# Second batch's steps set closer behind its convolution, with its expert table built in five parts among the tiles

## What was changed

Three things move; no arithmetic is added or taken out. For chunks 2 and 3 the steps from `stats4` to `gates` come in closer slots: 15 slots (23 to 37) where 26 were used (26 to 51), with two of the four up-projections in one slot. The places of the second batch are cut into five parts, one in each of the slots 46 to 50, and the comparison with 2048 columns becomes two of 1024. The second batch's table comes at slot 51, and SECOND_TABLE, from which its gathers may start, goes from slot 64 to 52. The slots of the tiles stay as they are. In the diff the old body of `places` is left out; it is the same operations in the same order, in one piece.

```diff
--- before.py
+++ after.py
@@ -1068,9 +1068,21 @@
       "x2": 15, "stats2": 17, "rstd2": 19, "norm2": 20, "spiral": 22, "prev": 24, "stats4": 26, "rstd4": 28,
       "norm4": 29, "turn2": 31, "h2t": 32, "up": 33, "down": 37, "x3": 40, "stats5": 41, "rstd5": 43, "norm5": 44,
       "turn3": 46, "xmt": 47, "logits": 48, "top": 49, "gap": 50, "gates": 51}
+CLOSE = {"stats4": 23, "rstd4": 24, "norm4": 25, "turn2": 26, "h2t": 26, "down": 29, "x3": 31, "stats5": 31, "rstd5": 32,
+         "norm5": 33, "turn3": 34, "xmt": 34, "logits": 35, "top": 36, "gap": 36, "gates": 37}
 TILES = 2 * SLOT_TILES
 TILES_FROM = START[1] + AT["gates"] + 5
-SECOND_TABLE = START[CH - 1] + AT["gates"] + 4
+
+
+def step_slot(c, k):
+
+
+    at = {AT[name]: close for name, close in CLOSE.items()}
+    at.update({AT["up"] + m: 27 + m // 2 for m in range(4)})
+    return START[c] + (at.get(k, k) if c >= 2 else k)
+
+
+SECOND_TABLE = step_slot(CH - 1, AT["gates"]) + 6
 
 
 def slot_of(n):
@@ -1206,12 +1218,16 @@
 
     def chunks_at(slot):
 
-        return [(c, slot - START[c]) for c in range(CH) if START[c] + FIRST[c] <= slot <= START[c] + AT["gates"]]
-
-    def half_at(slot, after):
-
-
-        return [h for h in range(2) if slot == START[2 * h + 1] + AT["gates"] + (after, 1 + 2 * after)[h]]
+        return [(c, k) for c in range(CH) for k in range(FIRST[c], AT["gates"] + 1) if slot == step_slot(c, k)]
+
+    def places_at(slot):
+
+        return [(h, part) for h in range(2) for part in range(5)
+                if slot == step_slot(2 * h + 1, AT["gates"]) + h * part]
+
+    def table_at(slot):
+
+        return [h for h in range(2) if slot == step_slot(2 * h + 1, AT["gates"]) + 1 + 4 * h]
 
     def tile_at_slot(slot):
 
@@ -1530,9 +1546,10 @@
                 tile_up(n)
             for c, k in chunks_at(slot):
                 step(c, k)
-            for h in half_at(slot, 0):
-                ranks(h)
-            for h in half_at(slot, 1):
+            for h, part in places_at(slot):
+                if part == 0:
+                    ranks(h)
+            for h in table_at(slot):
                 who(h)
             for n in tile_at_slot(slot):
                 tile_down(n)
@@ -1649,57 +1666,64 @@
                 own.mark(V.tensor_scalar(RW[:, 4 * c:4 * c + 4], EX[c][:], -0.5, 0.5, ALU.mult, ALU.add))
                 V.tensor_scalar(EW[:, 4 * c:4 * c + 4], EX[c][:], 0.5, 0.5, ALU.mult, ALU.add).then_inc(s["weights"], 1)
 
-        def places(h):
-
-
-            dve.wait_ge(s["ranks"], h + 1)
+        def places(h, part):
+
+
             ranks = RANK[h][:, 0:NE * HALF].rearrange("p (n e) -> p n e", e=NE)
             count = RANK[h][:, NE * HALF:NE * HALF + NE]
             tiles, cum, base, ones = TL[:, h, :], CUM[:, h, :], BASE[:, h, :], OH[:, h, :]
...
+            if part == 0:
+                dve.wait_ge(s["ranks"], h + 1)
+                own.mark(V.tensor_scalar(tiles, count, 1.0 / 128, 127.0 / 256, ALU.mult, ALU.add))
+                own.settle()
+                own.mark(V.tensor_scalar(tiles, tiles, ROUND, ROUND, ALU.add, ALU.subtract))
+                own.settle()
+                own.mark(V.tensor_tensor_scan(cum, ones, tiles, 0.0, ALU.mult, ALU.add))
+                own.settle()
+                own.mark(V.tensor_tensor(base, cum, tiles, ALU.subtract))
+                own.settle()
+                own.mark(V.scalar_tensor_tensor(POSE[:], base.rearrange("p (o e) -> p o e", o=1).to_broadcast([128, HALF, NE]),
+                                                128.0, ranks, ALU.mult, ALU.add))
+                own.settle()
+                for n, eq in enumerate((E1, E2)):
+                    own.mark(V.tensor_tensor(PQ[:, n], eq[:, HALF * h:HALF * h + HALF, :], POSE[:], ALU.mult))
+                own.settle()
+                own.mark(V.tensor_reduce(PF[:], PQ[:], AX.X, ALU.add))
+                own.settle()
+            if part == 1:
+                own.mark(V.tensor_scalar(TILE[:], place, 1.0 / 128, -127.0 / 256, ALU.mult, ALU.add))
+                own.settle()
+                own.mark(V.tensor_scalar(TILE[:], TILE[:], ROUND, ROUND, ALU.add, ALU.subtract))
+                own.settle()
+                own.mark(V.scalar_tensor_tensor(LANE[:], TILE[:], -128.0, place, ALU.mult, ALU.add))
+                if h:
+                    dve.wait_ge(s["table"], h)
+                own.mark(V.tensor_tensor(IN_TILE[:], repeated(t["numbers"][:, 0:SLOT_TILES]), spread(TILE[:], SLOT_TILES),
+                                         ALU.is_equal))
+                own.settle()
+                own.mark(V.tensor_scalar(WHO[:, :, 0, :], IN_TILE[:], t["lane"][:, 0:1], None, ALU.mult))
+                for n in range(2):
+                    own.mark(V.tensor_tensor(WHO[:, :, n + 1, :], IN_TILE[:],
+                                             spread(t["numbers"][:, 160 + 16 * n:176 + 16 * n], SLOT_TILES), ALU.mult))
+            if part in (2, 3):
+                at = slice(HALF * (part - 2), HALF * (part - 2) + HALF)
+                own.mark(V.tensor_tensor(IN_LANE[:, at, :], repeated(t["numbers"][:, 32:160])[:, at, :],
+                                         spread(LANE[:], 128)[:, at, :], ALU.is_equal))
+            if part == 3:
+                own.settle()
+                V.memset(HOLD[:], 0.0).then_inc(s["one_hots"], 1)
+            if part == 4:
+                own.mark(V.tensor_tensor(CMP[:], cum.rearrange("p (o e) -> p o e", o=1).to_broadcast([128, SLOT_TILES, NE]),
+                                         t["numbers"][:, 0:SLOT_TILES].rearrange("p (n o) -> p n o", o=1)
+                                         .to_broadcast([128, SLOT_TILES, NE]), ALU.is_le))
+                own.settle()
+                own.mark(V.tensor_reduce(TEF[:], CMP[:], AX.X, ALU.add))
+                own.settle()
+                own.mark(V.tensor_scalar(TEF[:], TEF[:], float(NE - 1), None, ALU.min))
+                own.settle()
+                V.tensor_copy(TE[h][:], TEF[:]).then_inc(s["te"], 1)
+                dve.wait_ge(s["te"], h + 1)
 
         def repeated(row):
             return row.rearrange("p (o c) -> p o c", o=1).to_broadcast([128, 2 * HALF, row.shape[1]])
@@ -1753,9 +1777,9 @@
                 tile_hidden(n)
             for c, k in chunks_at(slot):
                 step(c, k)
-            for h in half_at(slot, 0):
-                places(h)
-            for h in half_at(slot, 1):
+            for h, part in places_at(slot):
+                places(h, part)
+            for h in table_at(slot):
                 who(h)
             for n in tile_at_slot(slot):
                 tile_result(n)
```

More of the change, by code:

```diff
@@ L1658, in places @@
             tiles, cum, base, ones = TL[:, h, :], CUM[:, h, :], BASE[:, h, :], OH[:, h, :]
[L1659 to L1673, removed]
@@ L1674, in places @@
-            own.settle()
-            place = PF[:].rearrange("p n i -> p (n i)")
[L1676 to L1699, removed]
@@ L1700, in places @@
-            own.settle()
-            V.tensor_copy(TE[h][:], TEF[:]).then_inc(s["te"], 1)
-            dve.wait_ge(s["te"], h + 1)
+            place = PF[:].rearrange("p n i -> p (n i)")
+            if part == 0:
[16 more added lines that the diff above has]
+                own.settle()
```

## The program it belongs to

```python
x = x + attention(layernorm(x))          # [2, 1024, 128], 16 heads of 8, relative position bias
x = x + gated_ffn(layernorm(x))          # r * (relu(k)^2 @ W_v), with the row before mixed in
a = layernorm(x) * ln_w + ln_b
y = spiral_conv(a) + layernorm(x)        # the "convolution" of the change
h = layernorm(y)
x = x + y + silu(h @ w1 + b1) @ w2 + b2
xf = layernorm(x)                        # the tokens of the experts, 2 x 1024 rows
scores = softmax(xf @ gate_w.T)          # 8 experts
weights, chosen = top_k(scores, 2)
weights = weights / weights.sum(-1)
for e in range(8):                       # every row takes its two experts only
    y[chosen == e] = (silu(xf @ w1[e].T) * (xf @ w3[e].T)) @ w2[e].T
x = x + (y * weights).sum(of the two)
```

## Where the time went without the edit

| what | value |
|---|---|
| median of 3 executions | 668.11 us (664.5 to 669.16) |
| profiled execution | 663.5 us, span 661.6 us |
| busy share of the span | TensorE 85%, VectorE 77%, ScalarE 62%, GpSimd 25% |
| 505 to 520 us | TensorE busy 14.65 of 15.00 us, granted clock 0.91 |
| 540 to 560 us | TensorE busy 18.34 of 20.00 us, granted clock 1.00 |
| 560 to 577 us | TensorE busy 11.72 of 17.00 us, granted clock 0.97 |
| 577 to 600 us | TensorE busy 23.00 of 23.00 us, granted clock 0.95 |
| 600 to 620 us | TensorE busy 15.87 of 20.00 us, granted clock 1.00 |
| 620 to 645 us | TensorE busy 25.00 of 25.00 us, 155 matmuls, granted clock 1.00 |
| matmuls of the tiles by line | L1496 x184, L1509 x138, L1514 x46, L1524 x276 (46 tiles, 14 each) |

### Profiler output for the unedited kernel

One profiled execution on the slowest core, in us unless ns is written; L12 is line 12 of the kernel. 1 busy time (PEld: TensorE's weight loads), 2 busy tenths in 40 slices (PEclk: granted clock), 3 DMA queues, 4 the chain that ended last, 5 costly groups with the idle time before them and its releaser, 6 DMA issues. The chain is left out here.

```text
span 661.6 us, 15135 instructions
## 1 busy us (share of the span) xinstructions
PE 564.0 (85%) x5332; PEld 257.8 (39%) x5332; DVE 507.8 (77%) x1669; ACT 410.2 (62%) x730; POOL 162.4 (25%) x204
## 2 busy tenths in 40 slices
PE   5578999999999898989998999969706999699891
PEld 2311322332223222222332233537603777577670
DVE  6669699999999899999999997488496134734433
ACT  3330688888888788888887897542625435244340
POOL 4050400111001101110000001012117438377761
PEclk9865699999999899999999999989956999999996
DMA  4520412221134224422211301000101102113223
GB/s 117 144 74 3 124 36 48 70 69 45 40 71 69 87 67 145 110 51 47 57 47 25 84 6 31 9 5 1 32 0 35 31 21 71 26 38 104 78 43 96
DMA packets 47869, 37.36 MB, mean 56 GB/s; under 512 B 21142, under 2 KB 39567, under 8 KB 47759
## 3 DMA queue, kind: packets, MB, share of 16 engines
q1 hardware_dynamic: 42582, 25.32, 14.8%
q0 software_dynamic: 4784, 10.68, 6.6%
q10 hardware_dynamic: 430, 0.41, 0.2%
HBM read 27.12 MB, written 9.97 MB: 56 GB/s over the span
## 5 line engine op out<-in xcount | busy, mean ns | idle before, releaser
L567 ACT ACTIVATE sb_probs<-psB 128x128 f32<-128x128 f32 (+7 forms) x256 | 167.3, 653 | 60.9 <-PE psB L679 39.1
L653 PE MATMUL psA<-sb_k_operand,sb_q_operand 53*128 53x512 bf16 x512 | 181.6, 408 | 21.2 <-DMA sb_bias_table_parts<-bias_parts 9.0
L882 DVE TENSOR_REDUCE sb_max_parts<-psA 128x1 f32<-128x512 f32 x256 | 175.9, 687 | 23.5 <-PE psA L653 21.6
L664 PE MATMUL psB<-sb_q_operand,sb_k_operand 53*128 53x512 bf16 x512 | 159.3, 386 | 5.1 <-DMA sb_q_operand<-row_maxima 2.3
L698 PE MATMUL psV<-sb_probs,sb_v_operand 128*32 128x256 f32 x2048 | 157.4, 386 | 0.3 <-ACT sb_probs L567 0.3
L569 ACT ACTIVATE sb_probs<-psB,sb_far_bias 128x896 f32<-128x896 f32 (+6 forms) x224 | 153.7, 686 | 0.0
L887 DVE TENSOR_REDUCE sb_max_parts<-psA 128x1 f32<-128x352 f32 (+1 forms) x256 | 132.9, 519 | 0.0
L888 DVE CUSTOM_DVE_ANT_0 sb_band_scores<-psA,sb_bias_tables 128x160 f32<-128x160 f32 (+1 forms) x256 | 79.6, 311 | 0.0
L445 POOL COPY sb_v_operand<-sb_v_by_pair 128x64 f32<-128x64 f32 x32 | 7.6, 269 | 288.8 <-PE psB L679 277.6
L1496 PE MATMUL bank<-wt_w,context_T 128*128 x184 | 66.4, 482 | 9.5 <-DVE t_hm L1730 8.4
L664 PEld LDWEIGHTS psB<-sb_q_operand,sb_k_operand 53*128 53x128 bf16 x512 | 31.2, 94 | 101.9 <-ACT sb_probs L569 47.5
(11 more groups left out here) (292 smaller groups left out, 622.8 us busy)
## 6 DMA issues: line engine op xcount, KB each, us to landing
sb_k_operand<-k_parts SPq DMA_DIRECT2D x31, 96.0 KB
sb_k_operand<-k_parts SPq DMA_DIRECT2D x93, 32.0 KB
wt_w<-in_w POOLq DMA_DIRECT2D x8, 352.0 KB, 4.7
sb_bias_tables<-bias_vectors SPq DMA_DIRECT2D x16, 128.0 KB
xn_T<-rows_y SPq DMA_DIRECT2D x8, 256.0 KB, 4.1
sb_q_operand<-q_parts SPq DMA_DIRECT2D x32, 48.0 KB
context_rows<-context_T SPq DMA_DIRECT2D x60, 18.0 KB
x<-in_x SPq DMA_DIRECT2D x4, 256.0 KB, 4.5
```

The costliest lines, as they stand in the source:

```text
L567: ins = nc.scalar.activation(out[:, 0:edge], scores[:, 0:edge], ACT.Exp)
L653: nc.tensor.matmul(PA[slot % 3][:], QO[64 * a:64 * a + ROWS, p.set, 128 * qb:128 * qb + 128], KO[64 * a:64 * a + ROWS, p.set, at:at + 512] ...
L664: nc.tensor.matmul(PB[:, 1024 * a + lo:1024 * a + lo + 512], KO[64 * a:64 * a + ROWS, p.set, 128 * kb:128 * kb + 128], QO[64 * a:64 * a + ...
L882: nc.vector.tensor_reduce(mx[:, 0:1], score_bank(t, 0)[:], AX.X, ALU.max).then_inc(s["a_used"], 1)
```

## Forecast, written ahead of the run

Behind 505 us TensorE was taken to carry the tile stream, 2.26 us a tile, so only its idle time could be won. 7 - 2 - 1.5 = 3.5 us took 668.1 to 664.5 us, range 659.5 to 669.5.

## On the chip

The kernel now needs 0.87% more time.

The changed kernel takes 673.65 us at the median (23 executions, 666.62 to 677.37), the kernel before 666.47 us (23 executions, 661.87 to 670.28): a ratio of 1.0087, 95% interval 1.0061 to 1.0112. The ratio makes 5.8 us of the 666.47; the two medians lie 7.2 us apart. The forecast was 664.5 us.

A forecast was written before the change was run, and what follows sets the result against it.

The forecast's parts named there:

- 7 us of TensorE's idle time won: TensorE's waits on the second batch's block of places and smaller waits around 550 us should mostly vanish, 7 us gained.
- 2 us at the start: Second batch's steps ahead of tile 0 on VectorE push the first `t_hm` from 505.68 to about 509 us; 2 us charged.
- 1.5 us for GpSimd: About 33 bare tiles in place of 26, at GpSimd's 2.59 us against TensorE's 2.26: 2.3 us more shortage, 1.5 charged.
- its way to the other side: Chained steps in neighbouring slots stall TensorE 1 us in each of ten slots, GpSimd sets the rest: about 672 us.
- the block: Second batch's places as one block: TensorE's 5.21 us wait for `t_hm` plus 0.7 us, mostly to vanish in five parts.
- another 1.5 us: Smaller TensorE waits around 550 us, on steps that no longer stand there, should go: about 1.5 us gained.
- The first combination: TensorE's wait of 3.20 us at the first combination was to stay as it was.

## Looking back

### Why the prediction was wrong

The kernel was forecast 3.5 us faster, as 7 us of TensorE's idle time won, less 2 us at the start and 1.5 us for GpSimd. It became slower by a ratio of 1.0087, which is 5.8 us of 666.47, and by 7.1 us in the tail from the first batch's ranks to the last tile.

**The main cause: the second batch's last steps were set so close that TensorE waits for them.** With the steps from the residual addition to the expert weights (`x3` to `gates`) put back to their old spacing, the parts and the table following 6 slots later, and the rest of the change kept, tile 20 came 95.1 us after the ranks in place of 102.0, and the kernel took 662.05 us, a ratio to the kernel before of 0.9924. In the changed kernel each of these steps needs the one ahead of it on another engine, one slot back or in the same slot: TensorE stood 1.32 and 3.27 us for the last two normalised chunks and 1.82 us ahead of the ranks. Behind the longer waits it ran a while at the lower clock (four matmuls 2.61 us in place of 1.35, granted clock 0.84). Of the 7.0 us up to tile 20, 5.1 are idle time and 1.8 slower matmuls. The wait of 3.27 us is a matter of order too: VectorE did 2 us of chunk 2's choice of experts in the same slot ahead of the small operation that chunk 3's normalisation needed.

The step that failed is that the sum put these waits at nothing. The prediction knew them as its way to the other side, 1 us in each of ten slots and 672 us; they were three waits, not ten, and came to 7.0 us with the clock. The trace of the kernel before had the durations of the links (1.65 us for a normalisation), and the kernel's text has the slot with no tile in it.

**The start: late as said, but it costs next to nothing in the end.** The forecast had the first tile's product 3.3 us later and charged 2 us. It came 7.9 us later (30.1 us after the ranks, not 22.2): TensorE waited 11.44 us for the first turn behind the convolution, and did 57 matmuls in place of 33 before that product. Up to it TensorE was idle 19.5 us in place of 16.9. Yet with the late steps apart, where the product was as late (31.2 us), tile 20 came at 95.1 us, against 94.9 us in a kernel with the places in parts and every step in its old slot. TensorE did up-projections in that time which it no longer had to do among the tiles. The reverse holds as well: with all close steps three slots later the first product came at 24.2 us and the end at 170.3 us, no better than 167.5. There TensorE had the same last waits, and took 77.51 us in place of 74.44 for the same matmuls up to tile 20.

**The places in parts: right in kind, too large, and taken back.** The forecast put some 5.9 us on the block. With the parts alone in the kernel before, tile 20 came 3.3 us earlier: the wait of 5.21 us went, and waits of 1.49, 0.53 and some of 0.2 us came, as the table's one-hots (2.35 us of VectorE) still stand ahead of the table. The kernel took 665.73 us, 0.9997 of the kernel before, and its last tile came at the same 160.4 us. The forecast had another 1.5 us, from a smaller wait near 550 us. That wait (1.46 us, for a copy by ScalarE) is gone from the changed kernel, but the larger ones of the close steps stand in its place.

**GpSimd's rate: the size about right, the reason not.** The prediction charged 1.5 us because some seven more tiles would run bare, at 2.6 us a tile on GpSimd against 2.3 us on TensorE. Both rates hold: 2.61 and 2.29 us. The stretch that GpSimd holds up, tiles 20 to 31, took 28.4 us in place of 26.8, so 1.6 us. But the number of bare tiles does not set it. In the kernel with the parts alone, where every step kept its old slot, the same stretch took 28.5 us, 0.8 of it at the table and the rest in waits for gathers; with the late steps apart, where the steps end earlier than in the kernel before, it took 26.7. That the term comes near is luck. Gathers eight tiles ahead and seven buffers of results in place of five, with nothing else changed, brought the stretch to 25.2 us and the kernel to 668.25 us. The same edit on the parts alone gave 662.2 us, a ratio of 0.9947, and a tail 2.5 us shorter. A gain ahead of a stretch in which another engine is short is partly given back there, and this the prediction did not say of its 7 us.

**The first combination: a wait that stayed, and a clock that did not.** The prediction kept the wait there at 3.20 us, and it was 3.28. But the two matmuls behind it took 1.51 us in place of 0.83, with a granted clock of 0.72 in place of 1.00, and tiles 31 to 34 took 12.0 us in place of 10.3. The prediction has no term for this. All seven changed kernels show it, the kernel before does not, with one profile of each; why is open.

So by the tail: -3.3 us of the parts up to tile 20, +7.1 us of the close steps up to tile 20 (102.0 less the 94.9 of parts alone), +1.6 us of GpSimd and +1.7 us at the first combination, together +7.1 us.

### What to carry to other kernels

When steps of a chain that crosses engines are moved into neighbouring slots, add up one link (here 2 us of VectorE in front, 1.65 us of ScalarE) against what the waiting engine has to do meanwhile, above all in slots that hold no other work; and inside a slot put first what another engine waits for. Space by link length, not evenly: here the steps ahead of the down-projection could be close, at neither gain nor loss, and those behind it could not. Before a stall is paid for, look whether the engine that feeds the stretch behind it has any slack; if it is short, deepen its rings with the same change, or part of the gain is handed back.

### What was not expected of the hardware

- A TensorE wait can cost more than itself: after the wait of 3.27 us, four turns took 1.11 us in place of 0.60 to 0.66 and four matmuls 2.61 us in place of 1.35, so about 1.7 us on top. After a wait of 1.82 us and one of 0.69 us with 0.4 us of small matmuls between them, four matmuls took 2.71 us. Equal waits need not end alike: at the first combination waits of 3.20 to 3.28 us were followed by the lower clock in seven kernels, and one of 3.20 us in the kernel before by the full one.
- GpSimd leaves 0.30 us between two indirect transfers even when nothing holds it up, so a gather and a scatter of 0.98 and 1.02 us repeat every 2.61 us, above TensorE's 2.29 us for the 14 matmuls of a tile. Its busy share of the whole span, 24%, hides that it works for 85 us without a break.
- Up to tile 20 the tail repeats to 0.2 us or less between executions where the programs agree: the kernels with the places in parts alone, with and without deeper rings, have tile 20 at 94.9 us both, the changed kernel and the one with deeper rings at 102.0 and 102.2 us, while whole executions of one kernel scatter by some 6 us.
